# Four layers on one core: rstd on ScalarE, a pooled mean from pieces of x, three bits of a transform as sign products

## The diff under test

- Layer norms take rstd as Exp(-0.5 Ln(var + eps)) on ScalarE, where it was Sqrt on ScalarE and a reciprocal on VectorE.
- In the opening slices all three thirds of the convolution are products with diagonals on TensorE (one third before); the new diagonals are made by ScalarE in the arena. In the fourth slice of the overlapped images the one third that TensorE had goes to VectorE.
- The decay buffer holds six pairs (four before), and the exponentials are issued three pairs at a time (two before).
- The mean of x is summed on ScalarE from the pieces of x in each slice, and the mean of layer 0's normed part is added from its statistics, so that layer 1's taps no longer wait for the sum x + normed.
- Of the four bits of the forward sedenion transform, three are products with a 96x96 matrix of signs on TensorE beside the transposes, copied out by ScalarE; one stays on VectorE. The transform back is as before.
- The number of steps per slice in which VectorE adds two states ahead of TensorE goes from 22, 24, 10, 24, 24, 8 to 14, 11, 11, 24, 24, 8, and the due numbers of the streams are set anew.

```diff
@@ -161,6 +161,11 @@
         self.used += n
         return self.pools[self.parity][self.used - n:self.used]
 
+    def conv_diagonal(self, m, tap):
+        if m == ND - 1:
+            return self.conv_diag[:, tap, :]
+        return self.arena[:, (9 * m + tap) * 128:(9 * m + tap) * 128 + 128]
+
     def in_sequence(self, shares, *stages):
 
 
...
@@ -451,7 +456,14 @@
                                             k.t["lnv"][:, L3N1B, kc:kc + 1], start=kc == 0, stop=kc == 1)
         last.then_inc(b_mm, 1)
 
-    return dict(sync=sync, vector=vector, tensor=tensor)
+    def scalar(act):
+        for m in range(ND - 1):
+            for tap in range(9):
+                yield .3 + .03 * (9 * m + tap)
+                nc.scalar.activation(k.conv_diagonal(m, tap), k.t["ident"][:], ACT.Copy,
+                                     scale=k.t["conv_w"][:, m * 9 + tap:m * 9 + tap + 1]).then_inc(diagonals, 1)
+
+    return dict(sync=sync, scalar=scalar, vector=vector, tensor=tensor)
 
 
 
...
@@ -473,23 +485,22 @@
     return dict(sync=sync)
 
 
-def prepare(k, piece, work, loaded, conv_on_pe=True, banks_free=None):
+def prepare(k, piece, work, loaded, n_pe=1, banks_free=None):
 
 
     nc, v = k.nc, k.t["vec384"]
...
+    n_dve = ND - n_pe
     at = 1 if j == 0 else 2
     row0 = 0 if j == 0 else TR * j + 1
     rows = min(TR * j + TR + 1, H) - row0
     n_tok = rows * W
     off = (row0 - TR * j) * W
-    CONV = ND
-    XP = ND + ND - n_dve
+    XP = ND + n_pe
     DT = XP + 1
-    emptied = ([(copied, m + 1) for m in range(ND)] + [(u_done, 1)] * (ND - n_dve) + [(xp_done, 1)]
+    emptied = ([(copied, m + 1) for m in range(ND)] + [(u_done, n + 1) for n in range(n_pe)] + [(xp_done, 1)]
                + [(soft, 2 * m + 2) for m in range(ND)])
 
...
-            last = nc.tensor.matmul(bank(CONV)[:, 0:TT].rearrange("p (r c) -> p r c", c=W), k.conv_diag[:, tap, :],
-                                    k.xin[:, ND - 1, dy:dy + TR, dx:dx + W], start=tap == 0, stop=tap == 8)
-            if tap == 8:
-                last.then_inc(conv_pe, 1)
+        for third in range(n_pe):
+            m = n_dve + third
+            for tap in range(9):
+                yield .15 + (.3 if n_pe == 1 else .4) * (third + tap / 9) / n_pe
+                if tap == 0:
+                    pe.wait_ge(copied, m + 1)
+                    bank_free(pe, ND + third)
+                    if j in (0, NT - 1):
+                        pe.wait_ge(border, 3 if j == 0 else 1)
+                dy, dx = divmod(tap, 3)
+                last = nc.tensor.matmul(bank(ND + third)[:, 0:TT].rearrange("p (r c) -> p r c", c=W), k.conv_diagonal(m, tap),
+                                        k.xin[:, m, dy:dy + TR, dx:dx + W], start=tap == 0, stop=tap == 8)
+            last.then_inc(conv_pe, 1)
         yield .6
         for n, m in enumerate((*range(n_dve, ND), *range(n_dve))):
             pe.wait_ge(u_done, n + 1)
...
+            yield .5 if n_pe == 1 else .2 + .4 * (third + 1) / n_pe
+            act.wait_ge(conv_pe, third + 1)
+            nc.scalar.activation(piece.u[:, n_dve + third, :], bank(ND + third)[:, 0:TT], ACT.Silu,
+                                 bias=v[:, CONV_B, n_dve + third:n_dve + third + 1]).then_inc(u_done, 1)
         for m in range(n_dve):
             yield .55 + .01 * m
             act.wait_ge(conv, 8 * n_dve + m + 1)
@@ -629,7 +641,7 @@
                         k.d["x"][b].rearrange("(a p) n -> p a n", p=96)[:, :, TT * j:TT * j + n]).then_inc(loaded, 16)
 
 
-AHEAD = 2
+AHEAD = ND
 
 
 def scan(k, piece, before=None, following=None, begun=False, n_added=0):
@@ -638,7 +650,7 @@
     nc, v = k.nc, k.t["vec384"]
     bc_even, bc_odd, bc_next, decay, decay_next, inp, scanned, kept, times_c, summed, y_done, reset, product = k.sems(13)
     N = NS // 2 * ND
-    DG = 2
+    DG = ND
     DEEP = 2 * DG
     END = N + 2.0
     bc_in = (bc_even, bc_odd)
...
             yield .58 + .02 * m
             if m == 0:
-                dve.wait_ge(rstd, 1)
+                dve.wait_ge(rstd, 2)
                 dve.wait_ge(sq, ND)
             nc.vector.tensor_tensor(y[:, m, :], y[:, m, :], rs, ALU.mult).then_inc(norm, 1)
         for m in range(ND):
@@ -839,11 +848,17 @@
             nc.scalar.activation(sz[:, m, :], y[:, m, :], ACT.Square).then_inc(sq, 1)
         yield .38
         act.wait_ge(var_mm, 1)
-        nc.scalar.activation(rs, bank(VAR)[:, 0:TT], ACT.Sqrt, bias=k.eps[:]).then_inc(root, 1)
+        nc.scalar.activation(rs, bank(VAR)[:, 0:TT], ACT.Ln, bias=k.eps[:]).then_inc(rstd, 1)
+        act.wait_ge(rstd, 1)
+        nc.scalar.activation(rs, rs, ACT.Exp, scale=-.5).then_inc(rstd, 1)
         for m in range(ND):
             yield .45 + .05 * m
             act.wait_ge(z_mm, m + 1)
             nc.scalar.activation(sz[:, m, :], bank(Z + m)[:, 0:TT], ACT.Silu).then_inc(z_done, 1)
+        yield .6
+        for kc in range(2):
+            part = piece.x[:, kc, 0:TT]
+            nc.scalar.activation(part, part, ACT.Copy, scale=1.0 / L, accum_out=k.x_sums[:, kc, j:j + 1]).then_inc(x_mean, 1)
         for m in range(ND):
             yield .65 + .03 * m
             act.wait_ge(norm, m + 1)
@@ -905,6 +920,13 @@
         dve.wait_ge(root, 1)
         link(nc.vector.reciprocal(k.rs[:, 0:2], k.rs[:, 0:2]))
         nc.vector.scalar_tensor_tensor(shift, k.mv[:, 0, 0:4:2], -1.0, k.rs[:, 0:2], ALU.mult, ALU.mult).then_inc(rstd, 1)
+        dve.wait_ge(ended.x_mean, 2)
+        c.inc(nc.vector.tensor_reduce(k.pool[:], k.x_sums[:], AXX, ALU.add))
+        link(nc.vector.tensor_tensor(k.mv[:, 1, 0:2], k.mv[:, 0, 0:4:2], k.rs[:, 0:2], ALU.mult))
+        dve.wait_ge(rstd, 1)
+        link(nc.vector.tensor_tensor(k.mv[:, 1, 0:2], k.mv[:, 1, 0:2], shift, ALU.add))
+        c.inc(nc.vector.tensor_tensor(k.pool[:], k.pool[:], k.mv[:, 1, 0:2], ALU.add))
+        dve.wait_ge(own, c.n)
 
     def scalar(act):
         yield INSTANCE[2]
@@ -923,14 +945,15 @@
 
 
     nc, t = k.nc, k.t
-    loaded, x1, pooled, t_mm, tvec, w_mm, taps, border, own, w2_in, diagonals = k.sems(11)
+    x_first, x_second, x1, t_mm, tvec, w_mm, taps, border, own, w2_in, diagonals = k.sems(11)
     ready["border"], ready["summed_x"], ready["diagonals"] = (border, 3), (x1, 2), (diagonals, 8)
-    fused = k.fin
...
@@ -938,30 +961,23 @@
         def link(ins):
             dve.wait_ge(own, c.inc(ins))
 
-        for mo in range(2):
-            yield .1 * mo
-            if mo == 0:
-                dve.wait_ge(loaded, 16)
-            nc.vector.tensor_tensor(k.x1p[:, mo, 1:H + 1, 1:W + 1], fused[:, mo, :].rearrange("p (r c) -> p r c", c=W),
-                                    k.xres[:, mo, :].rearrange("p (r c) -> p r c", c=W), ALU.add).then_inc(x1, 1)
-
-        yield .6
+        yield .1
         dve.wait_ge(t_mm, 1)
         bn = t["bn"]
         link(nc.vector.tensor_scalar(k.tv[:], k.P[0:48, 0, 0:1], bn[:, 2:3], bn[:, 0:1], ALU.subtract, ALU.mult))
         link(nc.vector.tensor_scalar(k.tv[:], k.tv[:], k.bn_r[:, 0:1], bn[:, 1:2], ALU.mult, ALU.add))
         nc.vector.tensor_scalar(k.tv[:], k.tv[:], 0.0, None, ALU.max).then_inc(tvec, 1)
-        yield .75
+        yield .3
         dve.wait_ge(w_mm, 1)
         nc.vector.tensor_tensor(k.wts[:], k.P[0:96, 1, 0:8], t["b2"][:].rearrange("p a n -> p (a n)"), ALU.add).then_inc(taps, 1)
+        for mo in range(2):
+            yield .6 + .4 * mo
+            dve.wait_ge(x_in[mo], 16)
+            nc.vector.tensor_tensor(k.x1p[:, mo, 1:H + 1, 1:W + 1], fused[:, mo, :].rearrange("p (r c) -> p r c", c=W),
+                                    k.xres[:, mo, :].rearrange("p (r c) -> p r c", c=W), ALU.add).then_inc(x1, 1)
 
     def scalar(act):
-        for mo in range(2):
-            yield .2 + .2 * mo
-            act.wait_ge(x1, mo + 1)
-            nc.scalar.activation(fused[:, mo, :].rearrange("p (r c) -> p r c", c=W), k.x1p[:, mo, 1:H + 1, 1:W + 1],
-                                 ACT.Copy, scale=1.0 / L, accum_out=k.pool[:, mo:mo + 1]).then_inc(pooled, 1)
-        yield .8
+        yield .4
         act.wait_ge(taps, 1)
         for mo in range(2):
             for tap in range(4):
@@ -975,12 +991,11 @@
         nc.gpsimd.memset(k.x1p[:, :, 1:H + 1, W + 1], 0.0).then_inc(border, 1)
 
     def tensor(pe):
-        yield .55
-        pe.wait_ge(pooled, 2)
+        yield 0
         for kc in range(2):
             last = nc.tensor.matmul(k.P[0:48, 0, 0:1], t["w1"][:, kc, :], k.pool[:, kc:kc + 1], start=kc == 0, stop=kc == 1)
         last.then_inc(t_mm, 1)
-        yield .65
+        yield .15
         pe.wait_ge(tvec, 1)
         pe.wait_ge(w2_in, 16)
         for mo in range(2):
...
         yield .15
-        dve.wait_ge(root, 1)
-        nc.vector.reciprocal(k.rs[:], k.rs[:]).then_inc(rinv, 1)
-        dve.wait_ge(rinv, 1)
+        dve.wait_ge(rstd, 2)
         if windows is not None:
             nc.vector.tensor_scalar(k.rs[:], k.rs[:], k.t["flip"][:, 0:1], None, ALU.mult).then_inc(flipped, 1)
             dve.wait_ge(flipped, 1)
...
```

(131 more changed lines are left out.)

20 lines of the change are left out of this document (5 added, 15 removed).

## The program it belongs to

```
# layer 0, token order; u from a 3x3 depthwise convolution of 384 channels
x_act = silu(conv3x3(xin) + conv_b)
h = exp(delta * A) * h + (delta * u) * B        # 384 channels x 16 states
y = sum_s(h * C) + u * D_param
out = ((y - mu) * rsqrt(var + EPS) * ln_g + ln_b) * silu(z)
fused = fuse(out_proj(out));  x = x + (fused - mean) * rsqrt(var_hw + EPS)
# layer 1: the taps of a masked 3x3 convolution come from the mean of x
pooled = x.mean(axis=(2, 3));  t = relu(batchnorm(pooled @ w1.T));  wt = t @ w2.T + b2
# layer 2: layer norm, 2-D FFT, a small network on each frequency, inverse FFT, channel MLP
# layer 3: layer norm, 4x4 windows of 192 channels = 16 parts,
#          xw @ (sedenion table x w_sed), gelu, projection, layer norm, MLP
wf = einsum('ijk,jde->idke', SED_TABLE, w_sed)
```

## Where the time went without the edit

| what | value |
| --- | --- |
| median of 3 runs (lowest, highest) | 9012.83 us (9000.92, 9014.3) |
| profiled execution, its span | 9010.97 us, 9009.2 us |
| granted TensorE clock, mean | 0.846 |
| busy: PE, DVE, ACT, POOL | 7012.3 us (78%), 6984.2 (78%), 4576.7 (51%), 1223.4 (14%) |
| PE loading weights | 4209.4 us (47%) |
| idle of DVE L700 before a state's input, put to PE L763 | 340.7 us in 152 waits |
| idle of DVE L1250 (MLP sums), put to PE L1222 | 460.9 us in 144 waits |
| PE L1174, transposes of 96x96 for the layer norms | 1152, 326 ns each |
| PE L543, convolution taps by a diagonal | 270, 549 ns each |
| ACT table loads before L661, L1434, L1240 | 352, 141 and 115, 1283 ns each |

### Its profile

The page is one execution under the profiler, slowest core; times in us unless marked ns, Lnnn a source line. Parts: engine busy times, 40 slices in busy tenths (PEclk is TensorE's granted clock), DMA queues, the critical chain, the costliest instruction groups (busy, mean ns, idle before and its releaser), DMA issues. The chain is left out here.

```text
span 9009.2 us, 82429 instructions
## 1 busy us (share of the span) xinstructions
PE 7012.3 (78%) x29178; PEld 4209.4 (47%) x29178; DVE 6984.2 (78%) x10404; ACT 4576.7 (51%) x6985; POOL 1223.4 (14%) x1262
## 2 busy tenths in 40 slices
PE   5666777887779878797787877788777987878769
PEld 3232325753347424563256532565335742456258
DVE  6999789887898778978689878987789887894141
ACT  2444575456644565454753656445664456543421
POOL 1222111111111111111111111111111111110000
PEclk7898788887889878898788978888788987889889
DMA  2222222221221222212112222222212121221010
GB/s 73 72 66 70 59 59 62 58 64 52 57 64 50 66 56 58 67 55 70 46 53 67 60 62 60 58 59 63 56 54 69 48 63 56 58 69 42 23 38 16
DMA packets 195307, 517.63 MB, mean 57 GB/s; under 512 B 16142, under 2 KB 75196, under 8 KB 189212
## 3 DMA queue, kind: packets, MB, share of 16 engines
q1 hardware_dynamic: 194876, 512.11, 20.3%
HBM read 434.20 MB, written 77.86 MB: 57 GB/s over the span
## 5 line engine op out<-in xcount | busy, mean ns | idle before, releaser
L725 DVE TENSOR_TENSOR_SCAN scan_work<-decay,state,scan_work 128x384 f32<-128x384 f32 x2304 | 2210.5, 1000 | 3.3
L763 PE MATMUL psum<-scan_work,ident 128*128 128x384 f32 x3056 | 1487.5, 595 | 871.5 <-DVE scan_work L710 581.2
L755 POOL COPY state<-scan_work 128x2 f32<-128x2 f32 x1152 | 1196.1, 1038 | 6729.0 <-DVE scan_work L725 6729.0
L661 ACT ACTIVATE decay<-delta,A 128x384 f32<-128x384 f32 x2304 | 1227.5, 604 | 575.8 <-DVE scan_work L725 421.4
L700 DVE TENSOR_TENSOR scan_work<-delta_u,b_and_c 128x768 f32<-128x768 f32 x1152 | 1091.1, 947 | 496.7 <-PE psum L763 340.7
L763 PEld LDWEIGHTS psum<-scan_work,ident 128*128 128x128 f32 x3056 | 602.4, 221 | 1502.1 <-DVE scan_work L710 755.1
L705 DVE TENSOR_TENSOR scan_work<-scan_work,b_and_c 128x768 f32<-128x768 f32 x1152 | 1098.3, 953 | 32.8
L1666 PE MATMUL psum<-arena 96*96 96x144 f32 x6016 | 790.7, 291 | 117.2 <-PEq L226 117.2
L1666 PEld LDWEIGHTS psum<-arena 96*96 96x96 f32 x6016 | 772.8, 166 | 183.8 <-issue 161.9
L1401 PE MATMUL psum<-arena,fc_tiles 32*128 32x368 f32 (+1 forms) x2400 | 488.6, 664 | 275.8 <-ACT arena L1434 215.6
L1434 ACT ACTIVATE arena<-psum,fc1b 128x1104 f32<-128x1104 f32 (+1 forms) x400 | 473.1, 1183 | 320.0 <-PE psum L1401 317.6
(11 more groups left out here) (166 smaller groups left out, 9405.0 us busy)
## 6 DMA issues: line engine op xcount, KB each, us to landing
b_and_c<-bc_scratch SPq DMA_DIRECT2D x384, 768.0 KB, 5.1
arena<-w_hat_scratch SPq DMA_DIRECT2D x8, 2304.0 KB, 12.9
arena<-w_minus_scratch SPq DMA_DIRECT2D x40, 432.0 KB, 4.0
fused_scratch<-gates SPq DMA_DIRECT2D x48, 288.0 KB, 2.9
arena<-fused_scratch SPq DMA_DIRECT2D x8, 1728.0 KB, 12.8
arena<-in_x SPq DMA_DIRECT2D x8, 1728.0 KB, 13.8
spec_in_scratch<-arena SPq DMA_DIRECT2D x48, 288.0 KB, 3.5
arena<-spec_out_scratch SPq DMA_DIRECT2D x16, 864.0 KB, 10.1
```

What stands on the lines that cost most here:

```text
L661: nc.scalar.activation(k.a[:, n % DEEP, sub, :], of.delta[:, m, :], ACT.Exp, scale=k.A[:, at:at + 1]).then_inc(sem, 1)
L725: nc.vector.tensor_tensor_scan(k.hw[:, n % 3, sub, :], k.a[:, n % DEEP, sub, :], k.hw[:, n % 3, sub, :], k.state[:, at:at + 1], ALU.mult, ...
L755: nc.gpsimd.tensor_copy(k.state[:, m * NS + 2 * p:m * NS + 2 * p + 2], k.hw[:, n % 3, :, TT - 1]).then_inc(kept, 1)
L763: last = nc.tensor.matmul(piece.acc[m][:, 0:TT], k.t["ident"][:], k.hw[:, n % 3, sub, :], start=p == 0 and sub == 0, stop=p == NS // 2 - 1 ...
```

## Measured

New time over old: 0.9692, so faster.

The changed kernel takes 8733.23 us (median of 3 runs, 8721.56 to 8740.92) against 9012.83 us: 0.9692 of before, 95% interval 0.967 to 0.9714, faster by 279.6 us. Its profiled execution has a span of 8719.8 us.

What follows compares the result with a forecast made beforehand. VectorE was taken to bound the opening, VectorE and TensorE to wait for each other in the overlapped images; 77 + 220 + 15 = 312 us less gave 8700 us, between 8580 and 8860.

Steps and rivals of the forecast that it cites:

- 77 (opening): Opening, six slices: 10.4 + 2.5 us less VectorE work a slice, all of it showing, 77 us less.
- 220 (overlapped images): Seven overlapped images: of some 255 us of VectorE work lost, 220 us taken as showing.
- 15 (last image): Last image: 15 us less, where the transform and the pooled mean stand in the open.
- shed VectorE work shows: Overlapped images: most work taken off VectorE shortens the time, 220 of some 255 us.
- 76 us had been forecast for them: State additions: 140 of 776 leave VectorE at 540 ns each, 76 us.
- as many would go on the other side of each switch: ScalarE: besides about a third of 352 decay table loads, as many go on the other side of each switch.
- the loads' going shortens the waits of TensorE behind Gelu: ScalarE: fewer table loads of 1283 ns shorten the waits of Gelu and of TensorE behind it.
- the forecast 12.9: Opening slice: VectorE work falls by 10.4 + 2.5 us, 12.9 us in each of six slices.
- never waits: Opening: VectorE, busy 107.2 of 109 us, never waits, so all its saved work shows.
- 62 forecast: Six opening slices: 18 convolution taps of about 0.58 us leave VectorE, 62 us.
- 38 us more per image: TensorE gains 20 matmuls of 595 ns and 96 sign products near 326 ns, less 9 taps of 549 ns.
- The forecast's rival: TensorE alone sets the overlapped images, costing 266 us against 77 back, ending near 9200 us; chance of slower 0.05.

## Afterwards

### Why the total was right and the way to it was not

**The total.** 8700 us were forecast, within 8580 to 8860, and 8733 us measured; the terms were 77 (opening) + 220 (overlapped images) + 15 (last image). They came out as 50.9, 239.4 and none. That the middle term came within 20 us is luck, as the next part shows: the forecast gave the new due numbers no place in its sum, and they decide it.

**The step that failed: "shed VectorE work shows".** The forecast let 220 of some 255 us of VectorE work show in the seven overlapped images, because VectorE is busy 942.5 of 1150 us there. The sum came true (VectorE's busy time fell by 241 us, the stretch by 239 us), but not for that reason. The time of the seven overlapped images alone, in seven kernels. "Reduced" stands for all changes of the work together (rstd, forward transform, numbers of additions, convolution taps, pooled mean), with what they add to TensorE and ScalarE; the idle time of VectorE is the stretch less its busy time:

| work | pairs at a time | due numbers | seven images, us | against before | VectorE idle, us |
| --- | --- | --- | --- | --- | --- |
| of before | two | of before | 7396.2 | 0 | 1396 |
| reduced | two | of before | 7388.1 | -8 | 1626 |
| of before | three | of before | 7572.6 | +176 | 1572 |
| reduced | three | of before | 7576.8 | +181 | 1817 |
| of before | three | new | 7333.1 | -63 | 1330 |
| reduced | two | new | 7406.5 | +10 | 1645 |
| reduced | three | new | 7156.7 | -239 | 1398 |

The main cause of the measured gain is the fit of the three parts in the overlapped images. In the order of before, 238 us less VectorE work gave 8 us. With the new due numbers and three pairs at a time the same work gave 176 us (7333.1 to 7156.7). And the new due numbers are worth 420 us where the work is reduced and three pairs go at a time (7576.8 to 7156.7), 240 us where the work is that of before (7572.6 to 7333.1), and nothing where the work is reduced and two pairs go at a time (7388.1 to 7406.5). The work alone gave 8 us there and three pairs alone lost 176 us; the new due numbers alone, with before's work and two pairs, were not tried, so what they give by themselves stays open.

The median times say the same with less precision in the small figure. The work alone made the whole kernel 74 us faster, 54.5 us of that in the opening, which leaves some 20 us for the rest. The same work on top of the new due numbers and three pairs made it some 209 us faster (0.9924 to 0.9692 of before), 48.6 us of that in the opening, which leaves some 160 us.

**Where the shed work goes when the order does not fit.** With the work alone changed, VectorE had 238 us less to do and 230 us more idle time: it stood 53 us longer behind TensorE's state additions (L712 waits for L775; 20 more additions per image are TensorE's), and 87 us behind the sign products. With the due numbers of before and three pairs, the first of these waits reached 505.2 us. In the changed kernel it is 300.9 us, less than the 340.7 us of before, and the wait for the second product of the MLP (L1276) 251.7 us, less than 291.2. In all, VectorE idles as long in the changed kernel (1398 us) as before (1396 us): the new order and three pairs took away what the reduced work had added in idle time, and so the stretch shrank by what VectorE's work did. The view of waits of its seven overlapped images:

```profile
DVE scan_work L712 <- PE psum L775: 300.9, 121, 9.1
...
DVE arena L1276 <- PE psum L1248: 251.7, 89, 21.6
...
PE psum L1427 <- ACT arena L1460: 204.1, 128, 4.8
...
DVE scan_work L717 <- issue: 97.7, 7, 15.1
```

**Put back one by one, the parts cost less than their VectorE time.** In the changed kernel the forward transform put back on VectorE cost 54 us in the overlapped images, for 107 us more of VectorE's busy time; the wide reciprocal 43.5 for 102, the additions 57 for 63 (busy 5758.7 to 5821.8; 76 us had been forecast for them at 540 ns each). Only the state additions come near one for one. The due numbers stayed those of the changed kernel each time, so these costs hold whatever misfit that brings.

**Why the transform pays half.** VectorE's last butterflies need all sign products, and VectorE stood 13.6 us for them in one image (97.7 us in all seven), where it had stood 0.6 us in an image of before. Through the whole of that stand TensorE was busy with the transposes, the sign products and a few other products, and ScalarE, which copies them out, was busy 7.28 us (columns: stretch, its length, busy time of PE, PEld, DVE, ACT and POOL, granted clock, DMA share, GB/s):

```profile
3543.94:3557.54 13.60, 13.60 (x141) 12.60 (x140) 0.00 (x1) 7.28 (x29) 0.00 (x0) 1.00 0.00 1
```

With the wait moved behind other work the time stayed at 8729 us, as VectorE then waited up to 10.8 us for the copies of the next piece, 86 us more in seven images. So the stand is not misplaced waiting: TensorE sets the pace there.

**The table loads.** That about a third of the 352 loads ahead of the decays should go was right: 223 are left. That as many would go on the other side of each switch was wrong. All table loads together went from 919 to 848 only, since Exp behind Ln brings a load of its own each time (80 of them) and all other places together lost only 22. And that the loads' going shortens the waits of TensorE behind Gelu was wrong: the wait of TensorE for Gelu (L1460, L1434 before) in the overlapped images is 204.1 us, where it was 195.1. With three pairs alone it was 286.8 us and the kernel 182 us slower. The Trainium skill, in "ScalarE: Activation LUTs", section "Table sets: the hidden batching unit", says that ln and then exp need one load, since one set holds both. The trace of this kernel does not bear that out as it was built: L851 (Ln) and L853 (Exp) have 48 loads each in front of 48 activations. The 1283 ns for a load in the same page's section "What ACT_TABLE_LOAD costs" is what the rows show.

**The opening.** VectorE set its pace, 107.30 of 109.09 us. Its busy time per slice fell to 96.26 us, 11.0 us for the forecast 12.9, and its idle time rose from 1.8 to 5.0 us, so the slice took 101.25 us, 7.8 us less. Over the whole opening VectorE's busy time fell by 69.3 us for the forecast 77, and its idle time rose by 18.4 us. The forecast read "never waits" as if it would stay so. 2.2 us of the new idle time in the slice stand before the sum that needs ScalarE's softplus, which holds two table loads of 1.28 us; in the same slice of before it held one (L596), and VectorE did not wait there (view of waits of the slice after, the timeline of ScalarE after, and then before):

```profile
DVE delta L628 <- ACT delta L608: 2.2, 1, 2.2
```

```profile
439.83 1.28 ACT L606 ACT_TABLE_LOAD   x1
441.13 1.16 ACT L606 ACTIVATE delta<-delta 128x1152 f32<-128x1152 f32 x1
442.31 1.28 ACT L608 ACT_TABLE_LOAD   x1
443.60 1.16 ACT L608 ACTIVATE delta<-delta 128x1152 f32<-128x1152 f32 x1
```

```profile
455.98 1.17 ACT L594 ACTIVATE delta<-delta 128x1152 f32<-128x1152 f32 x1
457.16 1.28 ACT L596 ACT_TABLE_LOAD   x1
```

The reciprocal is not what fell short there: put back, it cost 13.8 us in the opening, of 15.2. That leaves 37 us for the convolution's taps, of 62 forecast; they were not put back alone.

**The last image.** 15 us were forecast from the transform and the pooled mean; it took 690.8 us for 689.9. TensorE is its busiest engine (548 us for 534 before, VectorE 143 us), and the sign products are TensorE's work: with the forward transform back on VectorE the last image took 683.3 us. So the transform costs some 7.5 us there, and the other changes gave back about as much (689.9 to 683.3).

**TensorE's load.** 38 us more per image were forecast, from the mean time of one matmul record for each product. Two things are wrong in that, and they work against each other: each product is two records here (3336 less 3056 records for 140 more additions), and records overlap, so that one costs less than its mean (3056 of 595 ns took 1487.5 us). With the work alone changed, TensorE's busy time per image rose by 18 us (845 to 863). In the changed kernel matmul records rose by 214 per image, but the busy time fell from 845 to 834 us, with the granted clock up from 0.85 to 0.88. The forecast's rival, that TensorE alone sets the overlapped images and the time ends near 9200 us, fell: with 140 additions taken off TensorE and put back on VectorE the kernel became 53 us slower. What raised the clock was not isolated; the work alone gave 0.86 in the same stretch, order and three pairs alone 0.86, all together 0.88.

### What to carry to other kernels

Where the order of each engine is fixed ahead and two streams share the engines, shed work turns into waits until the order is set anew for it: 238 us less on the busiest engine gave 8 us in the old order (some 20 by the median times) and 176 us in one that fits (some 160). Judge a part of such a change only with the order made for it, and forecast the sum of an 82% busy engine's savings as an upper figure, not as what shows. Only where one engine is busy 98% of a slice do its savings show at once, and even there only until the next engine's chain comes up (7.8 of 11.0 us).

### What the runs showed of the hardware that was not expected

Ln followed at once by Exp of the same tile cost a table load of 1283 ns before each of the two, in all 48 pieces. Issuing exponentials six at a time instead of four took 94 table loads off the front of the decays of the kernel before (352 to 258) and 195 us off ScalarE's busy time in the overlapped images, and made the kernel 182 us slower.
